# Node passes of a four-layer graph network: feature rows split 128 + 32 instead of 80 + 80, coefficients on GpSimd

**Profile.** The page is one execution under the profiler, slowest core; times in us unless marked ns, Lnnn a source line. Parts: engine busy times, 40 slices in busy tenths (PEclk is TensorE's granted clock), DMA queues, the critical chain, the costliest instruction groups (busy, mean ns, idle before and its releaser), DMA issues. The chain is left out here.

```text
span 7105.0 us, 123699 instructions
## 1 busy us (share of the span) xinstructions
PE 6358.3 (89%) x33230; PEld 3583.8 (50%) x33230; DVE 5377.1 (76%) x11036; ACT 3066.7 (43%) x7353; POOL 3778.4 (53%) x2846
## 2 busy tenths in 40 slices
PE   8989999688768998788869799999999999999998
PEld 7854444355548888666659533333333333333332
DVE  6668888666659999533348588888888888888886
ACT  6644344387757677545548522222222222222221
POOL 7326666477754434477730155555555555555554
PEclk9889999899988888888889899999999999999999
DMA  7877777444434444344448678878888878787885
GB/s 281 323 259 221 222 228 227 115 70 69 70 66 159 159 161 158 106 66 68 68 126 299 246 278 272 278 274 282 273 285 275 274 273 278 273 281 274 280 279 191
DMA packets 766744, 1490.37 MB, mean 210 GB/s; under 512 B 178764, under 2 KB 295692, under 8 KB 766536
## 3 DMA queue, kind: packets, MB, share of 16 engines
q1 hardware_dynamic: 571016, 1215.09, 49.3%
q0 software_dynamic: 174048, 177.15, 13.8%
q10 hardware_dynamic: 21600, 97.20, 3.6%
HBM read 1182.90 MB, written 306.12 MB: 210 GB/s over the span
## 5 line engine op out<-in xcount | busy, mean ns | idle before, releaser
L1686 POOL TENSOR_TENSOR e_rs<-e_rs,e_a 128x1024 f32<-128x1024 f32 x392 | 935.2, 2386 | 1247.1 <-DVE e_rv L1906 1247.1
L1893 DVE TENSOR_TENSOR e_ft<-e_tb,e_a 128x1536 f32<-128x1536 f32 x392 | 688.5, 1756 | 390.5 <-PE e_tb L1979 390.5
L1996 PE MATMUL e_acc<-e_rs,e_w 128*64 128x512 f32 x3136 | 926.9, 603 | 7.9 <-POOL e_rs L1686 7.9
L676 POOL DMA_INDIRECT table_X<-e_so,e_si x392 | 632.0, 1612 | 418.8 <-DMA table_X<-e_so,e_si 251.4
L1996 PE MATMUL e_acc<-e_rv,e_w 128*64 128x512 f32 x2352 | 780.7, 597 | 0.0
L2005 PE MATMUL e_acc<-e_ft,e_w 128*32 128x512 f32 x4704 | 751.7, 598 | 0.0
L1906 DVE TENSOR_TENSOR e_rv<-e_rv,e_a 128x1536 f32<-128x1536 f32 x392 | 687.2, 1753 | 1.1 <-DMA e_rv<-e_spill_v 1.1
L1893 DVE TENSOR_TENSOR e_ft<-e_tb,e_xv 128x1536 f32<-128x1536 f32 x392 | 685.3, 1748 | 0.0
L1493 POOL TENSOR_SCALAR n_zh<-n1b_h,n_zb 128x160 f32<-128x160 f32 x392 | 261.1, 675 | 440.8 <-ACT n1b_h L289 440.8
L1901 DVE TENSOR_TENSOR e_rs<-e_rs,e_a 128x1024 f32<-128x1024 f32 x392 | 477.4, 1218 | 18.8 <-DMA e_rs<-e_spill_s 18.8
L1996 PEld LDWEIGHTS e_acc<-e_rs,e_w 128*64 128x64 f32 x3136 | 242.9, 136 | 492.9 <-issue 482.6
(11 more groups left out here) (208 smaller groups left out, 14796.6 us busy)
## 6 DMA issues: line engine op xcount, KB each, us to landing
e_rs<-e_spill_s SPq DMA_DIRECT2D x784, 512.0 KB, 6.1
e_rv<-e_spill_v SPq DMA_DIRECT2D x1568, 192.0 KB, 5.9
e_ev<-in_ea SPq DMA_DIRECT2D x196, 384.0 KB
e_es<-in_ea SPq DMA_DIRECT2D x98, 512.0 KB
e_xv<-e_spill_v SPq DMA_DIRECT2D x196, 192.0 KB
table_AGG<-n_zero ACTq DMA_DIRECT2D x49, 648.0 KB
n_a<-table_AGG SPq DMA_DIRECT2D x98, 324.0 KB
table_HZ<-n_h ACTq DMA_DIRECT2D x49, 644.0 KB, 3.6
```

Source lines behind the costliest of these rows:

```text
L676: pool.indirect_dma_start(self.core.d[self.table], bass.IndirectOffsetOnAxis(ap=self.index[at.b][:, t:t + 1], axis=0), self.out[at.b][:, t ...
L1686: pool.tensor_tensor(o, o, A0[at.b][:, :].unsqueeze(1).broadcast_to([P, 2, GR]), ALU.mult).then_inc(ss_made.sem, 1)
L1893: dve.tensor_tensor(FT[c % 2][:, 3 * h:3 * h + 3, :], TB[2 * (c % 2) + h][:, :].unsqueeze(1).broadcast_to([P, 3, GR]), x[at.b][:, :, :], A ...
L1996: ins = pe.matmul(AS[S * half:S * (half + 1), :], lhs, rhs, start=j < 2, stop=True, skip_group_check=True)
```

**Starting point.**

| what | value |
|---|---|
| time, median of 3 | 7099.14 us |
| profiled execution, its own time | 7106.62 us |
| its span | 7105.0 us |
| PE / DVE / ACT / POOL busy, share of the span | 89% / 76% / 43% / 53% |
| TensorE's granted clock, mean | 0.938 |
| n0, n1, n3 on the timeline | from 0 to about 430 us; from about 2120 to 2910 us; from about 3690 to 4010 us |
| n1: L1542, L1544, L1547 (coefficients), each 128x4, on DVE | 163, 162, 165 ns |
| n1: L1581 (copy of z, 128x4) on DVE | 205 ns |
| n1: L1493 (z times h, 128x160) on POOL | 675 ns, 4 in a step |

**Reference program.**

```python
h = jnp.maximum(_layernorm(x, axis=-1), 0.0)            # before every layer
# layer 0, node part:  x + h + h @ Wu[:160] + bu   (+ edge part, added later by scatter)
upd = jnp.concatenate([node_features, agg], axis=-1) @ Wu + bu
# layer 1, node part: z is node_vec1, cnt the number of edges into a node, at least 1
#   x2 = x + z * (h @ Wsc) + conv * alpha, with conv and alpha each agg * z / cnt / sqrt(96)
return sc + alpha * conv
# layer 2, node part:  x3 = x2 + z * (h2 @ Wsc2) * sin(pi/8)   (+ edge part)
# layer 3, node part:  x3 + h3 + h3 @ blockdiag(Lu_s, Lu_v)     (+ edge part)
```

**Change tried.** The 160 features of a tile are split into a large part of 128 and a small part of 32 (96 and 64 in n0, where row 97 of the weight holds the bias). The large parts are transposed as before, four to a bank. The small parts are transposed by an ordinary product with the identity, and land side by side: small parts of different tile pairs are put under each other in one bank, at partitions 0, 32, 64 and 96 in n3, 0 and 32 in n1, 0 and 64 in n0. One copy moves them all, so ScalarE makes 3 copies in a step of n3 and n0 in place of 4, and 2 in each norm of n1 as before, one of them half as long. The product of a small part reads only its own 32 (or 64) partitions, against a copy of the weight's last rows that lies at the same partitions; these products are issued so that neighbours read different partitions and write different banks.

In n1 three things move besides. GpSimd makes the products of the coefficients and the copy of z, one step after another; VectorE keeps the maximum and the reciprocal of the count. TensorE transposes z times h, which GpSimd makes anyway, for norm b, one step later than it transposed h. VectorE adds the final rows two tiles at a time (128x320, no factor), five steps back in place of four.

```diff
-    def __init__(self, core, ctx, name, tiles, eps, kb=HALF, width=D):
+
+
+    def __init__(self, core, ctx, name, tiles, eps, first=P, bias=False, width=D):
         nc = core.nc
-        self.core, self.tiles, self.eps, self.kb, self.width = core, tiles, eps, kb, width
+        self.core, self.tiles, self.eps, self.width = core, tiles, eps, width
+        self.F, self.R, self.K = first, D - first, first + bias
         self.pairs = tiles // 2
+        self.side = min(P // self.R, self.pairs)
+        self.blocks = tiles // self.side
         self.chunks = tiles // 4
         two = lambda what, shape: [sbuf(nc, ctx, f"{name}_{what}{b}", shape) for b in range(2)]
         self.H = two("h", [P, tiles * width])
-        self.HT = two("ht", [HALF if kb == HALF else P, self.chunks, 2, GR])
+        self.HT = two("ht", [P, self.chunks, GR])
+        self.HR = two("hr", [P, self.blocks, P])
         self.st, self.mv = two("st", [P, tiles, 6]), two("mv", [P, tiles, 2])
         self.sd, self.rs, self.nm = two("sd", [P, tiles]), two("rs", [P, tiles]), two("nm", [P, tiles])
-        self.TP = banks(nc, ctx, f"{name}_tp", 2 * self.chunks)
+        self.TP = banks(nc, ctx, f"{name}_tp", self.chunks)
+        self.TR = banks(nc, ctx, f"{name}_tr", 1)[0]
...
+        self.turned = core.count(f"{name}_turned", self.chunks + 1)
+        self.ht_ready = core.count(f"{name}_ht_ready", self.chunks + 1)
...
+    def relu(self, act, at, x, read=None):
+
+        read = self.turned if read is None else read
         act.wait_ge(self.inv.sem, self.inv.at(at))
         if at.has(2):
-            act.wait_ge(self.turned.sem, self.turned.at(at.back(2)))
+            act.wait_ge(read.sem, read.at(at.back(2)))
...
+    def place_of(self, t):
+
+        return t // 2 % self.side * self.R, t // 2 // self.side * 2 + t % 2
+
+    def turn(self, pe, at, rows, ready):
+        if at.has(1):
+            pe.wait_ge(self.ht_ready.sem, self.ht_ready.at(at.back(1)))
         for c in range(self.chunks):
-            for h in range(2):
-                k = 2 * c + h
-                if at.has(1):
-                    pe.wait_ge(self.ht_ready.sem, self.ht_ready.at(at.back(1), k + 1))
-                for t in range(4 * c, 4 * c + 4):
-                    if h == 0:
-                        pe.wait_ge(self.h_ready.sem, self.h_ready.at(at, t + 1))
-                    ins = pe.transpose(self.TP[k][0:HALF, (t % 4) * P:(t % 4 + 1) * P],
-                                       self.H[at.b][:, t * self.width + h * HALF:t * self.width + (h + 1) * HALF],
-                                       self.core.eye)
-                ins.then_inc(self.turned.sem, 1)
+            for t in range(4 * c, 4 * c + 4):
+                pe.wait_ge(ready.sem, ready.at(at, t + 1))
+                ins = pe.transpose(self.TP[c][0:self.F, (t % 4) * P:(t % 4 + 1) * P],
+                                   rows[:, t * self.width:t * self.width + self.F], self.core.eye)
+            ins.then_inc(self.turned.sem, 1)
+        for t in range(self.tiles):
+            r0, k = self.place_of(t)
+            ins = pe.matmul(self.TR[r0:r0 + self.R, k * P:(k + 1) * P],
+                            rows[:, t * self.width + self.F:t * self.width + D], self.core.eye, start=True, stop=True)
+        ins.then_inc(self.turned.sem, 1)
 
     def copies(self, act, at):
         if at.has(2):
             act.wait_ge(self.mixed.sem, self.mixed.at(at.back(2)))
         for c in range(self.chunks):
-            for h in range(2):
-                k = 2 * c + h
-                act.wait_ge(self.turned.sem, self.turned.at(at, k + 1))
-                act.activation(self.HT[at.b][0:HALF, c, h, :], self.TP[k][0:HALF, :], ACT.Copy
-                               ).then_inc(self.ht_ready.sem, 1)
-
-    def mix(self, pe, at, lin, added, per_pair):
-
-        for q in range(self.pairs):
-            if at.has(1):
-                pe.wait_ge(added.sem, added.at(at.back(1), per_pair * (q + 1)))
-            pe.wait_ge(self.ht_ready.sem, self.ht_ready.at(at, 2 * (q // 2) + 2))
-            for t in (2 * q, 2 * q + 1):
-                o = self.LP[q][:, (t % 2) * D:(t % 2 + 1) * D]
-                x = self.HT[at.b][:, t // 4, :, (t % 4) * P:(t % 4 + 1) * P]
-                pe.matmul(o, x[0:HALF, 0, :], lin[0:HALF, 0:D], start=True, stop=False)
-                ins = pe.matmul(o, x[0:self.kb, 1, :], lin[0:self.kb, D:2 * D], start=False, stop=True)
-            ins.then_inc(self.mixed.sem, 1)
+            act.wait_ge(self.turned.sem, self.turned.at(at, c + 1))
+            act.activation(self.HT[at.b][0:self.F, c, :], self.TP[c][0:self.F, :], ACT.Copy
+                           ).then_inc(self.ht_ready.sem, 1)
+        act.wait_ge(self.turned.sem, self.turned.at(at))
+        act.activation(self.HR[at.b][0:self.side * self.R, :, :].rearrange("p g n -> p (g n)"),
+                       self.TR[0:self.side * self.R, 0:self.blocks * P], ACT.Copy).then_inc(self.ht_ready.sem, 1)
+
+    def mix(self, pe, at, lin, added, per_pair, residual=None):
+
+
+        pe.wait_ge(self.ht_ready.sem, self.ht_ready.at(at))
+        out = [self.LP[t // 2][:, (t % 2) * D:(t % 2 + 1) * D] for t in range(self.tiles)]
+        for t in range(self.tiles):
+            if at.has(1) and t % 2 == 0:
+                pe.wait_ge(added.sem, added.at(at.back(1), per_pair * (t // 2 + 1)))
+            pe.matmul(out[t], self.HT[at.b][0:self.K, t // 4, t % 4 * P:(t % 4 + 1) * P], lin[0:self.K, 0:D],
+                      start=t % 2 == 0, stop=True, skip_group_check=True)
+        if residual is not None:
+            for t in range(self.tiles):
+                pe.matmul(out[t], self.core.eye, residual[:, t * D:(t + 1) * D],
+                          start=False, stop=True, skip_group_check=True)
+        for one in range(2):
+            for t in range(one, self.tiles, 2):
+                r0, k = self.place_of(t)
+                ins = pe.matmul(out[t], self.HR[at.b][r0:r0 + self.R, k, :], lin[r0:r0 + self.R, D:2 * D],
+                                start=False, stop=True, skip_group_check=True)
+                if one:
+                    ins.then_inc(self.mixed.sem, 1)
...
+        ln = Norm(core, ctx, name, TN, eps, 96 if with_agg else P, with_agg, D + with_agg)
...
-                dve.memset(zero[:, :], 0.0).then_inc(const, 1)
-                for b in range(2):
-                    if kb > HALF:
-                        dve.memset(ln.HT[b][64:128, :, :, :], 0.0).then_inc(const, 1)
-                    else:
-                        dve.memset(ln.HT[b][64:HALF, :, :, :], 0.0).then_inc(const, 1)
-                if kb > HALF:
-                    dve.wait_ge(const, 4)
+                if with_agg:
+                    dve.memset(zero[:, :], 0.0).then_inc(const, 1)
                     for b in range(2):
-                        dve.memset(ln.HT[b][96:97, :, 1, :], 1.0).then_inc(const, 1)
-
-                for h in range(2):
-                    o = w["lin"][0:HALF, h * D + h * HALF:h * D + (h + 1) * HALF]
-                    dve.tensor_tensor(o, o, core.eye[0:HALF, 0:HALF], ALU.add).then_inc(fold, 1)
+                        dve.memset(ln.HT[b][96:97, :, :], 1.0).then_inc(const, 1)
+
+                o = w["lin"][0:ln.F, 0:ln.F]
+                dve.tensor_tensor(o, o, core.eye[0:ln.F, 0:ln.F], ALU.add).then_inc(fold, 1)
+                for r0 in range(0, P, ln.R):
+                    o = w["lin"][r0:r0 + ln.R, D + ln.F:2 * D]
+                    dve.tensor_tensor(o, o, core.eye[r0:r0 + ln.R, r0:r0 + ln.R], ALU.add).then_inc(fold, 1)
...
+        inverse = core.count("n1_inverse", 2)
         coef = core.count("n1_coef", 5)
         scaled = core.count("n1_scaled", T)
         summed = core.count("n1_summed", T)
-        zb_ready = core.count("n1_zb_ready", 1)
-        y_ready = core.count("n1_y_ready", T)
+        y_ready = core.count("n1_y_ready", T // 2)
...
                         if at.has(4):
-                            sp.wait_ge(zb_ready.sem, zb_ready.at(at.back(4)))
+                            sp.wait_ge(summed.sem, summed.at(at.back(4)))
                         sp.dma_start(X[at.rest][:, :], rows(d["X1"], at)).then_inc(x_in.of(at), 16)
                         sp.dma_start(A[at.rest][:, :], rows(d["AGG"], at)).then_inc(x_in.of(at), 16)
                         sp.dma_start(Z[at.rest][:, :], rows(d["Z"], at)).then_inc(x_in.of(at), 16)
-                    if at.within(5, n):
-                        p = at.back(5)
+                    if at.within(6, n):
+                        p = at.back(6)
                         sp.wait_ge(y_ready.sem, y_ready.at(p))
...
+                def coefficients(p):
+
+                    f = cf[p.b]
+                    pool.wait_ge(inverse.sem, inverse.at(p))
+                    if p.has(2):
+                        pool.wait_ge(scaled.sem, scaled.at(p.back(2)))
+                    if p.has(4):
+                        pool.wait_ge(zh_ready.sem, zh_ready.at(p.back(4)))
```

(170 more changed lines are left out.)

1 line of the change is left out of this document (removed).

**Estimate beforehand.** VectorE was taken to bound n1, TensorE n3, DMA engines and TensorE closely n0. Savings of 108, 27 and 25 us sum to 160 us, partly taken back by new waits: 6950 us predicted, between 6890 and 7040.

**Effect.** Change in run time: -1.0%.

The changed kernel takes 7028.4 us (median of 4 runs, 7016.2 to 7031.7) against 7097.9 us before on the same chip: ratio 0.9898, 95% interval 0.9881 to 0.9915. It is 70 us faster, where 149 us were forecast; the time lies inside the predicted range.

The account below looks back on a forecast made before the run.

Parts of the forecast that it names:

- n1, forecast 108 us: n1: VectorE's busy time falls from 7.76 to 6.7 us a step; a step takes 7.1 us, 1.1 us less, times 98.
- TensorE had to follow: n1: 56 instructions a step, small ones counted at half, 40 full ones at 0.155 us, are 6.2 us, under 7.1.
- The way given for a slower result: Node passes: small products don't overlap, costing 55 us per plain pass and 45 us in n1: 7250 us; chance of slower 0.05.
- the waits on GpSimd's z times h: n1: new waits, above all on this product made by GpSimd, take back some of the 160 us sum.
- n3, forecast 27 us less: n3: TensorE falls to about 5 us a step, ScalarE and transfers come next; 6.0 us a step, 0.55 less, 49 steps.
- n0, forecast 25 us less: n0: transfers are 7.3 us of an 8.27 us step; a step takes 0.5 us less.
- Edge passes: The four edge passes: untouched by the change.

Follow-up runs that it names:

- early signals: Changed kernel, with n0 and n3 products issued in two halves of four tiles, each half signalling two pairs, not all four signals at the end: 7008.7 us.
- early starts: Changed kernel with early signals, large products of first four tiles starting after ScalarE's first copy, last four after the second, small ones after all three: 6980.2 us.

**Why the prediction was right in direction and wrong in size.**

**The cause of the gain.** n1 was bound by VectorE, and three coefficient products, a copy and two of four final sums left it. With that relief kept and the old 80 + 80 split put back in n1, the kernel took 7005.4 us against 7091.5 us (ratio 0.988, 0.986 to 0.990); with the new split in all three node passes and VectorE's work in n1 as before it took 7092.8 us (ratio 1.000, 0.999 to 1.001). n1 itself went from 820.0 to 733.9 us with both, 735.6 with the relief alone and 816.6 with the split alone. So the gain of 70 us is n1's, and it goes with the relief of VectorE. The relief came with other changes in n1 that no run took out: sums five steps back in place of four, z times h transposed in place of h, another order of the work on TensorE and ScalarE. But VectorE is 94% busy before and after, and 0.83 us of the 0.90 us by which its step fell (8.23 to 7.33 us) is work that it no longer has.

**n1, forecast 108 us, measured 86 us.** The mechanism was right, the size was a quarter too large. VectorE's work in a step fell from 377.2 / (2338/48) = 7.74 us to 377.4 / (3057/56) = 6.91 us, 0.83 us and not 1.05. The row of before, for 400 us of n1 (busy us and instructions of PE, PEld, DVE, ACT, POOL; clock, DMA share, GB/s):

```profile
2300.00:2700.00 400.00, 362.08 (x2338) 348.06 (x2336) 377.15 (x1844) 282.20 (x679) 159.07 (x244) 0.85 0.49 160
```

The forecast added up the busy times of single groups, and VectorE's instructions overlap at their ends: in this stretch of before the busy times of its groups add up to some 407 us, the engine's own busy time is 377. And the copy of z had stood in a wait of which a part is still there. Before, the statistics began 0.34 us after the end of the sums, with the copy between them:

```profile
2400.78 1.25 DVE L1576 SCALAR_TENSOR_TENSOR n_x<-n1a_lp,n_z,n_tmp 128x160 f32<-128x160 f32 x4
2401.95 0.33 DVE L1581 COPY n_zb<-n_z 128x4 f32<-128x4 f32 x1
2402.37 1.00 DVE L259 BATCH_NORM_STATS2 n1b_st<-n_x 128x6 f32<-128x160 f32 x4
```

After, they begin 0.20 us after it, with nothing between:

```profile
2402.68 1.25 DVE L1605 SCALAR_TENSOR_TENSOR n_x<-n1a_lp,n_z,n_tmp 128x160 f32<-128x160 f32 x4
...
2404.13 1.00 DVE L266 BATCH_NORM_STATS2 n1b_st<-n_x 128x6 f32<-128x160 f32 x4 [0.20 <-DVE n_x L1605]
```

**TensorE had to follow, and did.** The forecast counted TensorE's instructions in n1 at the low clock of before (0.155 us each, at 0.85). That clock was not given: with the same 80 + 80 instructions, in another order, and VectorE relieved, it was 1.00 and a step took 7.31 us. The way given for a slower result, small products that don't overlap and 8 more instructions at full price, did not come about: 16 small ones take a third of the time of 16 large ones (below). Nor did the waits on GpSimd's z times h, for which the forecast took back some 11 us: neither TensorE nor VectorE waits for it in 400 us of n1. The new waits that cost stood in n3.

**n3, forecast 27 us less, measured 16 us more; n0, forecast 25 us less, not shown.** With the old split back in both plain passes the kernel took 7012.3 us against 7096.0 us (ratio 0.988, 0.987 to 0.990; the changed kernel has 0.990, 0.988 to 0.992): together the two passes gained nothing that could be measured. With the split and VectorE unrelieved the whole kernel came out at 1.000 of before. For n3 itself the loss repeats: three kernels with the split there took 346.5 to 351.1 us in it, two with the old n3 took 335.2 and 340.4 us.

The step that failed: the forecast let TensorE's work in n3 fall from 6.3 to about 5 us a step, which it did, and then took the next largest busy time, ScalarE's or the transfers' (5.6 us each), for the bound, 6.0 us a step. A step took 6.90 us. (ScalarE's 5.6 us was its time with all four copies; with three it measured 208.55 / (2352/56) = 5.0 us.) The largest busy share was taken for the bound, and the waits from engine to engine, and the clock that TensorE gets when it waits, were put at nothing. The new order of the products has two waits that the old one had not: no product starts before all three copies are there, and no final sum before nearly all products are done. TensorE in n3 of the changed kernel (start, duration, idle before):

```profile
3779.90 2.44 PE L339 MATMUL n_lp<-n_w,n_ht 128*128 128x160 f32 x16 [0.77 <-ACT n_hr L328]
3782.27 0.82 PE L348 MATMUL n_lp<-n_w,n_hr 32*128 32x160 f32 x16
3783.03 2.50 PE L311 MATMUL n_tp<-ident,n_h 128*128 128x128 f32 x8
3785.46 0.66 PE L316 MATMUL n_tr<-ident,n_h 128*32 128x128 f32 x16
3787.36 3.97 PE L339 MATMUL n_lp<-n_w,n_ht 128*128 128x160 f32 x16 [1.24 <-ACT n_hr L328]
3791.26 0.82 PE L348 MATMUL n_lp<-n_w,n_hr 32*128 32x160 f32 x16
```

16 large products take 2.44 us to the last end, and the 16 small ones behind them 0.76 us to the next start, against 3782.27 - 3779.90 = 2.37 us for the large: 3.1 times as quick, so the work did shrink. (The Trainium skill, "TensorE: Matmul & The Clock Gate", section "Measured speedup vs the span model", has 3.07 times for four such row tiles of 512 columns; the trace agrees at 160 columns.) But in front of the next products TensorE idles 1.24 us for the small copy, and then the same 16 large products take 3.97 us: the granted clock from 3787.36 to 3791.26 us is 0.59, so for most of them it was at 1.2 GHz, not 2.4. This happened in 12 of the 49 steps of n3 (4.16 us in the mean): ten times after an idle stretch of 1.2 to 1.6 us, while 18 other such stretches were followed by products at full speed. It made the products 12 x 1.7 = 20 us longer, where n3 lost 16 us. Between slow steps n3 is as fast as before: from 3693.70 to 3752.87 us there are nine steps without one, and they take 6.57 us each (6.56 before). So by these rows the low clock accounts for nearly all that n3 lost. (The same page of the Trainium skill says in "HAM oscillation — how this bites in real kernels" that waits for DMA of some 3 to 5 us between bursts of products let the clock fall back; here it fell though no idle stretch of TensorE before its products was over 1.6 us.)

The waits were tried by themselves. In the kernel before, holding the final sums back until all products were done cost 0.47% (0.28 to 0.66; 7123.2 us against 7096.0), with n3 at 355.9 us (335.2 without) and the clock full, so there, where TensorE has 6.3 us of work in a step, the late signal costs time by itself. In the changed kernel, early signals and early starts together gave 6980.2 us against 7096.0 (ratio 0.984, 0.982 to 0.986, where the change as it was had 0.990); from the third step of n3 on the large products ran at the full clock, and n3 took 334.9 us. No run took the waits out of the changed kernel and left the low clock in, or the other way round: the early starts removed both.

**What the forecast of n3 would have missed even so.** At the full clock a step of n3 takes about the same in all of these: 6.56 us before, 6.54 us with the waits taken out, 6.57 us in the nine steps of the changed kernel (the last five of them 6.41). So TensorE at 96% busy was not alone in setting the step of 6.56 us: in the changed kernel its instructions need 2.37 + 0.76 + 1.02 + 0.66 = 4.8 us a step at the full clock, from start to start, a quarter less than the 6.3 us busy of before, and the step hardly moved. What sets these 6.5 us was not isolated. With the waits gone, VectorE's statistics wait for their input (20.4 us in 290 us of n3, 12.9 us before), at a DMA share of 85% and 299 GB/s, both as before; that speaks for the loop of load, four buffers and store, but no run took it apart. Likewise in n0, where the DMA engines were 94% busy in the changed kernel and 97% with the waits out: there the transfers leave little, and single profiles of the same n0 differ by 21 us (430.9 and 409.3 us), nearly the 25 us of the forecast. With the new split n0 took 407.5 to 409.9 us in three profiles; whether the split gave n0 anything stays open.

**Edge passes.** They were taken as untouched, and are, within what repeats: the pass of layer 0 took 943 to 959 us in the eight profiled kernels with the same code, the last one 3104 to 3106 us in all.

**What to carry to other kernels.**

Take work off the engine that is busy to 94% and check that the others can follow: that part of a forecast held here, less what overlaps at the ends of instructions. For any other stage, follow one group of data round through all engines, and count for each wait whether it is for the first part or for the last; a reordering that makes an engine's work shorter but releases it all at the end can cost what it saves. An engine with less to do also idles more between bursts, and its clock may fall with it: count the saved work at the clock that it will have.

**What the runs showed of the hardware.**

The granted clock of TensorE went with the longest waits in front of its products, more than with its busy share. Each row is a stretch of 250 to 500 us of one pass; the wait is the longest of the products for ScalarE's copies:

| pass, kernel | longest wait, us | TensorE busy | granted clock |
|---|---|---|---|
| n1, before | 2.2 | 91% | 0.85 |
| n1, new split, VectorE not relieved | 1.9 | 88% | 0.89 |
| n3, changed | 1.6 | 82% | 0.94 |
| n3, changed, with early signals | 1.4 | 88% | 0.97 |
| n3, before, final sums held back | 1.3 | 92% | 1.00 |
| n1, changed | 1.1 | 88% | 1.00 |
| n3, before | 0.7 | 96% | 1.00 |
| n1, old split, VectorE relieved | 0.6 | 91% | 1.00 |

In n1 the same 48 instructions a step ran at 0.85 with steps of 8.2 us and at 1.00 with steps of 7.3 us, at a busy share of 91% both times. No run changed a wait alone, so that the wait is the cause is not shown, and it does not foretell the single drop: in n3 of the changed kernel 28 idle stretches of 1.2 us or more stood before the products, and ten were followed by 1.2 GHz.

Small products ran beside each other: 16 instructions of 32 rows, four groups of partitions by turns and neighbours in different banks, took 0.76 us, 48 ns each, where products of 128 rows with the same 160 columns took 148 ns. With two groups only, 8 instructions took 0.74 us, 93 ns each.
